# A transposed copy of y made on TensorE instead of loaded, one broadcast load split in two, and new orders for every engine

## The chip, the cores and the metric

The kernel runs on the 8 cores of one Trainium2 chip, one batch element to a core, without any exchange between cores. The metric is the device time of the slowest core in microseconds. The time before is 57.59 us, the median of three runs (56.87 to 59.49).

## The reference, cut to what matters

A core computes two transformer blocks one after the other on its x [112, 256] and its context y [375, 256], all in float32.

```
block 0:  h   = layernorm(x, g1, b1);  sa = causal_attention(h @ Wqkv, 16 heads) @ Wproj
          r   = x + sa + b_proj
          xq  = layernorm(r, g2, b2);  ys = layernorm(y, g2, b2)
          r   = r + attention(xq @ Wq2, ys @ Wk2, ys @ Wv2, 16 heads) @ Wproj2 + b_ed
          r   = r + relu(layernorm(x, g3, b3) @ W1 + b1) @ W2 + b2
block 1:  q, k, v = r @ Wq.T + bq, y @ Wk.T + bk, y @ Wv.T + bv
          out = softmax(where(mask == 0, -1e9, q @ k.T)) @ v + r
```

Two readings of y matter here. Block 0 needs the transpose of the *normalized* y. Block 1 needs the transpose of the *raw* y, for its k (one head, all 256 channels) and its v.

## The kernel before, in words

Every engine runs one straight list of steps. PE_ORDER, ACT_ORDER and DVE_ORDER at the top of the file are these lists, and each engine's function (`@block.tensor`, `@block.scalar`, `@block.vector`) walks its list in order; nothing overtakes within an engine. A step of PE names its PSUM bank behind the @. A bank holds one tile at a time: PE waits until ACT or DVE has evicted the tile before (`emptied_b`), and ACT or DVE waits until PE has filled it (`filled_b`). Which of ACT and DVE evicts a tile is told by the list in which its name stands. POOL computes the layer norms' reciprocal roots (line 309), the normalized y (line 328) and xb = x + b_proj (line 332), in the order of its code. SP issues all large loads in the order of its code (lines 276 to 292), on one queue.

The steps in the order of PE:

- `warm` and `sa_hide`: matmuls of 512 columns on a tile of zeros. `warm` writes nothing that is used; `sa_hide` opens the accumulation of a score bank. Both run before x has been normalized.
- `cols` transposes the packed bias and gain vectors. `x_T 0`, `x_T 1` transpose the normalized x (line 704); ACT and DVE then write x1T (for the attention) and x3T (for the feed-forward net). `pad` builds the padding mask, `sa_m` writes it into the four score banks.
- `k`, `q`, `sa_s`, `v`: projections and scores of the self-attention. `sa_max`, `sa_sub`, `sa_exp`, `sa_exps`: its softmax. `sa_t` transposes the probabilities, `sa_pv` multiplies by v, `sa_R` transposes the reciprocals of the sums, `sa_half` and `sa_proj` are the output projection.
- `k1 0`, `k1 1` (line 673 on PE, yT_sb and wkT_sb): block 1's k, early, from raw yT. `v1` (line 678, wvT_sb): its v, late.
- `y_T` transposes the normalized y, and `k2`, `v2` project it. `ffn_up` (line 673, x3T and w_sb, eight of them) and `ffn_d` (line 820) are the feed-forward net.
- `ln2_stats`, `ln2_hat`, `ln2_T` (line 773): residual (it needs xb, so b_proj), second layer norm, its transpose; then `q2`.
- `x_s n r` (line 833): the 16 score tiles of the cross-attention, each followed by `x_max` on DVE and `x_exp` on ACT. `x_t` (line 842): 48 transposes of the probabilities in 12 tiles. `x_pv`, `x_half`, `x_proj`, `pre_T`, `r2`: the rest of block 0.
- `q1`, `l1_s`, `l1_max`, `l1_exp`, `l1_t`, `l1_out`: block 1.

Raw yT comes from HBM as a second, host-transposed copy of y (`yT`, 384 KB a core); b_proj and b_v come together as one row of 2 KB, broadcast to 112 partitions (`rows`, 224 KB).

Of the kernel before, what the change touches and what calls it, by code (L numbers as in the profile page):

```python
# [38 lines left out]
def steps(text):  # L39
# [12 lines left out]
    v2 1 @0, x_s 1 3 @2, x_s 1 0 @4, x_s 1 1 @1, x_s 1 2 @5, ffn_up 6 @6, q2 1 @3, v2 2 @7, x_s 0 1 @0, x_s 0 0 @6,
    x_s 0 3 @1, x_s 3 2 @3, ffn_up 3 @4, ffn_d 0 @5, ffn_d 1, ffn_d 2, x_s 2 3 @2, x_s 2 0 @7, x_s 2 1 @4,
    x_s 0 2 @3, ffn_d 3, ffn_d 4, ffn_d 5, x_s 3 3 @6, x_s 2 2 @1, x_s 3 1 @0, x_s 3 0 @2, x_t 1 0 @4, ffn_d 6,
    ffn_d 7, x_t 0 0 @7, x_t 0 1 @3, x_t 2 2 @1, x_t 0 2 @4, x_t 2 1 @5, x_t 2 0 @2, x_t 1 2 @0, x_t 3 0 @6,
    x_t 1 1 @3, x_t 3 1 @1, x_t 3 2 @0, pre_T 0 @2, x_R 1 @6, x_R 0 @7, x_pv 0 0 @4, x_pv 0 1, x_pv 0 2,
# [3 lines left out]
    """)  # L60
ACT_ORDER = steps("""
    x_T 0, sa_m 2, sa_m 0, sa_m 3, q 0, k 1, q 1, sa_exps 3, sa_exp 1, sa_exp 2, sa_exp 0, sa_t 1, sa_t 3, sa_t 0,
    sa_t 2, y_T 1, ffn_up 0, k1 1, sa_R 0, sa_R 1, ffn_up 1, ffn_up 5, k2 0, ffn_up 7, k2 1, v2 0, x_exp 1 1, q2 1,
    x_exp 1 0, x_exp 1 2, x_exp 1 3, v2 2, x_exp 3 2, x_exp 0 0, x_exp 0 3, x_exp 0 1, x_exp 2 3, x_exp 2 1,
    x_exp 2 0, x_exp 0 2, x_exp 2 2, x_t 1 0, x_exp 3 0, x_exp 3 1, x_exp 3 3, x_t 1 2, x_t 2 0, x_t 0 0, x_t 1 1,
    x_t 3 1, pre_T 0, q1 1, v1 0, l1_exp, v1 2, l1_t 0, l1_t 1
    """)
DVE_ORDER = steps("""
    x_stats, identb, padb, cols, x_hat, pad, x_T 1, sa_m 1, k 0, y_stats, sa_max 1, sa_max 3, sa_sub 1, sa_max 2,
    sa_max 0, sa_sub 2, sa_sub 0, v, sa_sum 1, sa_sum 0, sa_rec 0, sa_sum 2, ffn_up 4, sa_rec 1, k1 0, sa_mul 0,  # L70
    sa_mul 1, y_T 0, ln2_stats, ln2_hat, ln2_T 0, ln2_T 1, ffn_up 2, q2 0, v2 1, x_max 1 1, ffn_up 6, x_max 1 0,
    x_max 1 2, x_max 1 3, x_max 3 2, ffn_up 3, x_max 0 0, x_max 0 3, x_max 0 1, x_max 2 3, x_max 2 1, x_max 0 2,
    x_max 2 0, x_max 2 2, x_max 3 0, x_max 3 3, x_max 3 1, pre2, x_rec 0, x_t 0 1, x_t 2 2, x_rec 1, x_t 3 0,
    x_t 0 2, x_t 2 1, x_R 0, x_t 3 2, x_R 1, x_mul 0, x_mul 1, pre_T 1, r2, q1 0, l1_max, l1_rec, v1 1, l1_r2,
    l1_out 0, l1_out 1
# [876 lines left out]
```

## Time and profile before

| | us |
|---|---|
| median of three runs | 57.59 (56.87 to 59.49) |
| the profiled execution | 57.58 |
| its span (core 2, the slowest) | 55.7 |
| spans of the other cores | 54.8 to 55.7 |
| PE busy | 50.7 |
| DVE, ACT, POOL busy | 34.8, 29.2, 10.7 |
| PE's first real transpose to its last matmul, core 2 | 6.20 to 53.30 |

The span runs from the first to the last instruction of a core. A timeline row gives the start, the time to the end of the last of the merged instructions, and in brackets the idle time of the engine ahead of it with what ended it. A matmul's own duration contains a latency that overlaps with the next one, so what a group of matmuls costs PE is read from its start to the start of the row behind it.

### The profile page before, as it was taken

The page shows a single profiled execution, that of the slowest core. Times are in us where ns is not written, and L with a number is a line of the kernel's source. Part 1 is how long each engine was busy: PE and PEld are TensorE (multiplying, and loading weights), DVE is VectorE, ACT ScalarE, POOL GpSimd, SP SyncE. Part 2 cuts the span into 40 slices and gives each one's busy share as a digit, 9 for nine tenths or more (in the row PEclk, how much of TensorE's full clock was granted, in tenths as well). Part 3 has the DMA queues.
Part 4 walks back from the last instruction along what each step waited for, and adds up shares of the span by engine and source line. Part 5 has one row for each costly group of instructions (what it writes and reads, how often), then busy time and mean ns, then how long its engine had stood idle before and what let it go on. Part 6 is the DMA issues. An engine that isn't in the chain of part 4 may idle for free.

```text
span 55.7 us, 1356 instructions; the slowest of 8 cores (54.8 to 55.7 us)
## 1 busy us (share of the span) xinstructions
PE 50.7 (91%) x442; PEld 36.8 (66%) x442; DVE 34.8 (62%) x101; ACT 29.2 (52%) x89; POOL 10.7 (19%) x30
## 2 busy tenths in 40 slices
...
GB/s 0 158 140 243 224 320 309 324 306 281 329 353 306 326 291 275 227 106 21 0 12 0 6 0 0 0 0 0 0 0 12 0 0 0 0 0 0 12 41 41
DMA packets 2706, 6.49 MB, mean 117 GB/s; under 512 B 320, under 2 KB 796, under 8 KB 2444
## 3 DMA queue, kind: packets, MB, share of 16 engines
...
HBM read 6.29 MB, written 0.11 MB: 115 GB/s over the span
## 4 chain that ended last, share of the span: by engine, by line
PE 50%; DMA 25%; SPq 10%; DVE 4%; issue 3%; POOL 2%; ACT 1%; DVEq 0%; POOLq 0%
DMA brow<-rows 25%; SPq L271 10%; PE banks L678 10%; PE banks L842 9%; PE banks L820 7%; PE banks L833 6%; PE banks L852 4%; PE banks L673 4%; PE banks L898 3%; PE banks L878 3%; PE banks L863 2%; PE banks L779 2%; POOL xb L332 1%; POOL rstd L309 1%; DVE rhat L593 1%
## 5 line engine op out<-in xcount | busy, mean ns | idle before, releaser
L418 ACT ACTIVATE prob<-banks,mx_x 112x375 f32<-112x375 f32 x16 | 9.0, 575 | 2.3 <-DVE mx_x L600 1.9
L600 DVE TENSOR_REDUCE mx_x<-banks 112x1 f32<-112x375 f32 x16 | 7.8, 539 | 1.8 <-PE banks L833 1.8
L673 PEld LDWEIGHTS banks<-x3T,w_sb 128*128 128x128 f32 x32 | 4.2, 191 | 1.7 <-issue 1.1
L673 PE MATMUL banks<-x3T,w_sb 128*128 128x112 f32 x32 | 5.0, 284 | 0.2 <-issue 0.2
L842 PEld LDWEIGHTS banks<-identf,prob 112*128 112x128 f32 x48 | 4.7, 141 | 0.7 <-ACT prob L418 0.5
L842 PE MATMUL banks<-identf,prob 112*128 112x112 f32 x48 | 5.0, 260 | 0.0
L691 PE MATMUL banks<-warm 128*128 128x512 bf16 x7 | 3.8, 630 | 1.2 <-DVE warm L471 1.2
L820 PE MATMUL banks<-w_sb,hT 128*112 128x256 f32 x16 | 4.0, 385 | 0.0
L576 DVE COPY prob2T<-banks 128x448 f32<-128x448 f32 x6 | 3.4, 616 | 0.4 <-PE banks L842 0.4
L328 POOL TENSOR_SCALAR yhat<-y_in,rstd,shift 128x256 f32<-128x256 f32 x3 | 3.6, 1223 | 0.1
L309 POOL TENSOR_TENSOR rstd<-veps,half 112x1 f32<-112x1 f32 (+1 forms) x3 | 2.0, 670 | 8.3 <-DVE veps L465 8.3
L833 PE MATMUL banks<-k2T,qT_x 32*112 32x375 f32 x32 | 3.6, 518 | 0.0
L418 ACT ACTIVATION_READ_ACCUMULATOR prob<-banks,mx_x 112x1 f32 x16 | 3.3, 204 | 0.0
L820 PEld LDWEIGHTS banks<-w_sb,hT 128*112 128x112 f32 x16 | 2.6, 177 | 0.9 <-issue 0.5
L678 PE MATMUL banks<-wkv_sb,xsT 128*128 128x256 f32 x12 | 3.2, 388 | 0.0
L421 ACT COPY prob2T<-banks 128x448 f32<-128x448 f32 x6 | 2.8, 551 | 0.6 <-PE banks L842 0.6
L678 PE MATMUL banks<-wvT_sb,yT_sb 128*128 128x256 f32 x12 | 2.9, 381 | 0.0
L673 PE MATMUL banks<-yT_sb,wkT_sb 128*128 128x375 f32 x8 | 2.8, 487 | 0.2 <-DMA wkT_sb<-wkT 0.2
L373 ACT ACTIVATE k2T<-banks,keep 128x375 f32<-128x375 f32 x2 | 1.2, 578 | 3.3 <-PE banks L673 3.3
L436 ACT ACTIVATE q1T<-banks,chan 128x112 f32<-128x112 f32 x1 | 0.4, 353 | 4.6 <-PE banks L673 4.6
L673 PE MATMUL banks<-xsT,wkv_sb 128*128 128x375 f32 x8 | 2.7, 480 | 0.0
L852 PE MATMUL banks<-prob2T,v2z 128*32 128x112 f32 x96 | 2.5, 260 | 0.0
...
## 6 DMA issues: line engine op xcount, KB each, us to landing
...
wq_sb<-wq SPq DMA_DIRECT2D x3, 256.0 KB, 11.2
wproj_sb<-wproj SPq DMA_DIRECT2D x2, 256.0 KB, 13.9
...
y_in<-y SPq DMA_DIRECT2D x1, 384.0 KB, 6.3
yT_sb<-yT SPq DMA_DIRECT2D x1, 384.0 KB, 7.6
wk_sb<-wk SPq DMA_DIRECT2D x1, 256.0 KB, 3.0
wv_sb<-wv SPq DMA_DIRECT2D x1, 256.0 KB, 6.9
```

The costliest lines, as they stand in the source:

```text
L271: sp.dma_start(dst, src).then_inc(loaded[name], 16)
L328: pool.tensor_scalar(yhat[:, j, :], y_in[:, j, :], rstd[:, 2 + j:3 + j], shift[:, j:j + 1], ALU.mult, ALU.subtract).then_inc(yhat_set, 1)
L418: act.activation(prob2[:, h, 0:J], tile(t)[0:T, 0:J], ACT.Exp, bias=mx["x"][:, h:h + 1], accum_out=sums["x"][:, h:h + 1]).then_inc(emptied ...
L576: dve.tensor_copy(prob2T[:, n, r, :, :], tile(s)[:, 0:NR * T].rearrange("p (q t) -> p q t", q=NR))\
L600: dve.tensor_reduce(mx["x"][:, h:h + 1], tile(f"x_s {n} {r}")[0:T, 0:J], AX.X, ALU.max, negate=True)\
L673: last = mm(t, wt[:, c, c0:c0 + P], rhs[:, c, :], start=(c == 0), stop=(c == CC - 1))
L678: last = mm(t, src[c], wt[:, c, c0:c0 + width], start=(c == 0), stop=(c == CC - 1))
L691: mm(banks[:, b, :], warm[:, 0:P], warm[:, :], start=True, stop=True)
L820: last = mm(of_bank("ffn_d 0")[0:T, 0:C], hT[:, n, :], w2[:, n, :], start=(n == 0), stop=(n == FC - 1))
L833: mm(of_bank(s)[0:T, 0:J], qT["x"][rows_r, c, :], k2T[rows_r, b, c, :], start=True, stop=True)\
L842: last = tr(t[:, T * i:T * i + T], prob2[:, h, P * r:P * r + P], identf[0:T, 0:T])
L852: last = mm(t[W * i:W * i + W, 0:T], v2z[:, r, b, P * c + W * i:P * c + W * i + W], prob2T[:, n, r, i, :], start=(b == r == 0), stop=(b == ...
```

## The change

Five things are changed.

1. The load of `yT` is gone. New steps `y_raw 0` and `y_raw 1` on PE transpose the loaded y (three 128x128 blocks each) into a PSUM bank, and ACT copies each bank to yT. k1 and v1 wait for these copies instead of for the load.
2. `rows` becomes two loads, `bproj` and `bv`, of 112 KB each on chip.
3. The loads are issued in another order: w_kv2, wproj and wvT move up, wq1 too, wq2 and `bv` down.
4. All three order lists and all banks are new. x_T 1 and x_T 0 stand side by side, ahead of pad; two of the 512-column matmuls stand behind them or are gone from ahead of them; seven `ffn_up` instead of six stand ahead of ln2_T.
5. ln2_T moves from DVE to ACT, ahead of k2 0 there. A 512-column `warm` stands between l1_t 0 and l1_t 1.

The start of PE's list, before. `warm` is the zero tile; the first of the rows behind cols_in that are not warm are the transposes of the normalized x.

```order
L691 MATMUL banks<-warm 128x512 x3
L720 MATMUL banks<-warm 128x512
L691 MATMUL banks<-warm 128x512
L696 MATMUL banks<-identf,cols_in 128x28
...
L691 MATMUL banks<-warm 128x512 x2
L720 MATMUL banks<-warm 128x512 x2
...
L704 MATMUL banks<-identf,xhat 128x112
L700 MATMUL banks<-padb,onesb 112x112
...
L710 MATMUL banks<-x1T,wk_sb 128x112 x2
...
L731 MATMUL banks<-kT_sa,qT_sa 112x112 x16
L678 MATMUL banks<-wv_sb,x1T 112x256 x2
L673 MATMUL banks<-yT_sb,wkT_sb 128x375 x4
```

and the same place now:

```order
L696 MATMUL banks<-warm 128x512 x4
L725 MATMUL banks<-warm 128x512 x3
L701 MATMUL banks<-identf,cols_in 128x28
L696 MATMUL banks<-warm 128x512 x2
L709 MATMUL banks<-identf,xhat 128x112 x2
L705 MATMUL banks<-padb,onesb 112x112
L725 MATMUL banks<-warm 128x512
L715 MATMUL banks<-x1T,wk_sb 128x112 x4
...
L736 MATMUL banks<-kT_sa,qT_sa 112x112 x16
L791 MATMUL banks<-identf,y_in 128x128 x6
L683 MATMUL banks<-wv_sb,x1T 112x256 x2
L678 MATMUL banks<-yT_sb,wkT_sb 128x375 x4
```

Nine of the 512-column matmuls stand ahead of the first transpose of x, where eleven stood; one more stands behind pad; and the six transposes of raw y stand between the scores (line 736) and v.

SP's queue, before:

```order
L271 DMA y_in<-y 128x768
L271 DMA wv_sb<-wv 128x512
L271 DMA yT_sb<-yT 128x768
L271 DMA wkT_sb<-wkT 128x512
L271 DMA w_sb<-w 128x2048
L271 DMA wq_sb<-wq 128x512
L271 DMA wproj_sb<-wproj 128x512
L271 DMA wkv_sb<-wkv 128x1024
L271 DMA brow<-rows 112x512
```

and now:

```order
L272 DMA y_in<-y 128x768
L272 DMA wv_sb<-wv 128x512
L272 DMA wkT_sb<-wkT 128x512
L272 DMA w_sb<-w 128x2048
L272 DMA wkv_sb<-wkv 128x1024
L272 DMA wproj_sb<-wproj 128x512
L272 DMA wvT_sb<-wvT 128x512
L272 DMA bproj_sb<-bproj 112x256
L272 DMA wq_sb<-wq 128x512 x2
```

yT (384 KB) no longer stands ahead of wkT, and ahead of b_proj stand 3568 KB where 3952 KB stood ahead of `rows`.

ACT's list around the second layer norm, before (xsT is y_T's eviction, k1T is k1's, hT is a `ffn_up`'s, k2T is k2's):

```order
L396 ACTIVATE xsT<-banks,chan 128x384
L424 ACTIVATE hT<-banks,chan 128x112
L393 ACTIVATE k1T<-banks,chan 128x375
L413 COPY recT_sa<-banks 128x112 x2
L424 ACTIVATE hT<-banks,chan 128x112 x2
L373 ACTIVATE k2T<-banks,keep 128x375
L374 ACTIVATE k2T<-banks,keep 128x375
L424 ACTIVATE hT<-banks,chan 128x112
L373 ACTIVATE k2T<-banks,keep 128x375
L374 ACTIVATE k2T<-banks,keep 128x375
L389 COPY v2z<-banks 128x8x16 x2
L418 ACTIVATE prob,sums_x<-banks,mx_x 112x375
```

and now (xqT is ln2_T's eviction, qT_x is q2's):

```order
L399 ACTIVATE xsT<-banks,chan 128x384
L354 ACTIVATE xqT<-banks,chan 128x112 x2
L374 ACTIVATE k2T<-banks,keep 128x375
L375 ACTIVATE k2T<-banks,keep 128x375
L427 ACTIVATE hT<-banks,chan 128x112
L377 ACTIVATE qT_x<-banks 128x112
L374 ACTIVATE k2T<-banks,keep 128x375
L375 ACTIVATE k2T<-banks,keep 128x375
L427 ACTIVATE hT<-banks,chan 128x112
L421 ACTIVATE prob,sums_x<-banks,mx_x 112x375 x3
```

k2 0 is now queued behind ln2_T, and q2 0 behind k2 0 and one `ffn_up`.

The diff, cut to its core (of the order lists only the ends, the rest reads as nothing):

```diff
 PE_ORDER = steps("""
-    warm 1 3 @0, warm 1 4 @1, warm 1 2 @2, sa_hide 0 @3, warm 1 1 @4, cols @5, sa_hide 3 @6, warm 1 7 @7,
-    warm 1 6 @0, sa_hide 2 @1, sa_hide 1 @2, warm 1 5 @4, x_T 0 @7, pad @0, x_T 1 @4, k 0 @5, q 0 @0, k 1 @7,
+    warm 1 2 @0, warm 1 4 @1, warm 1 1 @2, warm 1 6 @3, sa_hide 3 @4, sa_hide 1 @5, sa_hide 2 @6, cols @7,
+    warm 1 3 @0, warm 1 5 @1, x_T 1 @2, x_T 0 @3, pad @0, sa_hide 0 @7, k 0 @1, k 1 @2, q 0 @3, q 1 @0, sa_s,
+    y_raw 1 @1, y_raw 0 @3, v @0, k1 1 @2, k1 0 @1, sa_t 3 @3, sa_t 1 @5, sa_t 0 @4, ffn_up 5 @7, ffn_up 2 @2,
...
+    warm 1 7 @4, l1_t 1 @7, l1_out 0 @6, l1_out 1 @1
...
-            load_weight("yT", yT, yT_d)
             load_weight("wkT", wkT, wkT_d)
             load_weight("w1", w1, w1_d)
+            load_weight("wkv2", wkv2, wkv2_d)
+            load_weight("wproj", wproj, wproj_d)
+            load_weight("wvT", wvT, wvT_d)
+            load("bproj", bproj[:, :], bproj_d.to_broadcast([T, C]))
+            load_weight("wq1", wq1, wq1_d)
             load_weight("wq2", wq2, wq2_d)
-            load_weight("wproj", wproj, wproj_d)
-            load_weight("wkv2", wkv2, wkv2_d)
-            load("rows", brow[:, :, :].rearrange("p n c -> p (n c)"), rows.to_broadcast([T, 2 * C]))
             load_weight("w2", w2, w2_d)
             load("mask", mk_in[:, :], mask)
-            load_weight("wvT", wvT, wvT_d)
             load_weight("wproj2", wproj2, wproj2_d)
-            load_weight("wq1", wq1, wq1_d)
+            load("bv", bv[:, :], bv_d.to_broadcast([T, C]))
...
+                if kind == "y_raw":
+                    act.copy(yT[:, n, :], tile(s)[:, 0:JP]).then_inc(emptied[BANK[s]], 1)
...
+                if kind == "y_raw":
+                    t = into(s)
+                    pe.wait_ge(ident_set, 1)
+                    pe.wait_ge(loaded["y"], 16)
+                    for j in range(NJ):
+                        last = tr(t[:, P * j:P * j + P], y_in[:, j, P * n:P * n + P], identf[:, :])
+                    last.then_inc(filled[BANK[s]], 1)
...
                 if kind == "k1":
                     t = into(s)
-                    pe.wait_ge(loaded["yT"], 16)
+                    for c in range(CC):
+                        after(pe, f"y_raw {c}")
                     pe.wait_ge(loaded["wkT"], 16)
```

## Rows read from the trace of the kernel before

**Rows 1.** The page: busy time and share of the span, by engine.

```profile
PE 50.7 (91%) x442; PEld 36.8 (66%) x442; DVE 34.8 (62%) x101; ACT 29.2 (52%) x89; POOL 10.7 (19%) x30
```

**Rows 2.** Spans and granted clock of two cores.

```profile
core 2: 55.7 us, clock 1.000
...
core 6: 55.7 us, clock 1.000
```

**Rows 3.** Chain that ended last, core 2: start, us, what.

```profile
6.88 13.72 DMA brow<-rows
...
22.00 0.43 DVE res L588
```

**Rows 4.** Timeline of PE, core 2: start, us, instructions, idle before.

```profile
4.92 1.06 PE L720 MATMUL banks<-warm 128*128 128x512 bf16 x2
...
6.20 0.38 PE L704 MATMUL banks<-identf,xhat 112*128 112x112 f32 x1
...
7.28 0.71 PE L710 MATMUL banks<-x1T,wk_sb 128*128 128x112 f32 x4 [0.26 <-ACT x1T L353]
...
10.31 1.12 PE L678 MATMUL banks<-wv_sb,x1T 128*112 128x256 f32 x4
11.61 2.76 PE L673 MATMUL banks<-yT_sb,wkT_sb 128*128 128x375 f32 x8 [0.18 <-DMA wkT_sb<-wkT]
...
16.62 0.82 PE L785 MATMUL banks<-identf,yhat 128*128 128x128 f32 x6
17.27 0.60 PE L673 MATMUL banks<-x3T,w_sb 128*128 128x112 f32 x4
17.80 0.97 PE L752 MATMUL banks<-probT,vz 112*32 112x112 f32 x32
...
24.57 0.41 PE L773 MATMUL banks<-identf,rhat 112*128 112x112 f32 x2 [0.21 <-DVE rhat L593]
24.93 1.10 PE L678 MATMUL banks<-wkv_sb,xsT 128*128 128x256 f32 x4
25.87 0.59 PE L779 MATMUL banks<-xqT,wq_sb 128*128 128x112 f32 x4
...
51.77 1.53 PE L898 MATMUL banks<-v,p1T 128*112 128x128 f32 x12 [0.43 <-ACT p1T L447]
```

**Rows 5.** Timeline of PE, core 6.

```profile
12.56 2.76 PE L673 MATMUL banks<-yT_sb,wkT_sb 128*128 128x375 f32 x8 [1.57 <-DMA wkT_sb<-wkT]
...
24.73 0.36 PE L773 MATMUL banks<-identf,rhat 112*128 112x112 f32 x2
```

**Rows 6.** Timeline of PE, core 4: the same two matmuls as the first row of rows 4.

```profile
4.63 0.59 PE L720 MATMUL banks<-warm 128*128 128x512 bf16 x2
```

**Rows 7.** Timeline of DVE, core 2.

```profile
5.01 0.41 DVE L481 TENSOR_SCALAR xhat<-x_in,mv,rstd 112x256 f32<-112x256 f32 x1
```

**Rows 8.** Timeline of ACT, core 2.

```profile
6.69 0.44 ACT L353 ACTIVATE x1T<-banks,chan 128x112 f32<-128x112 f32 x1 [3.50 <-PE banks L704]
...
11.69 0.35 ACT L406 ACTIVATE prob<-banks,mx_sa 112x112 f32<-112x112 f32 x1 [2.02 <-DVE mx_sa L538]
...
17.67 0.69 ACT L396 ACTIVATE xsT<-banks,chan 128x384 f32<-128x384 f32 x1
...
24.41 0.57 ACT L373 ACTIVATE k2T<-banks,keep 128x375 f32<-128x375 f32 x1 [3.28 <-PE banks L673]
```

**Rows 9.** DMA issues of core 6: KB, us from the issue's start to landing.

```profile
yT_sb<-yT SPq DMA_DIRECT2D x1, 384.0 KB, 7.6
...
wv_sb<-wv SPq DMA_DIRECT2D x1, 256.0 KB, 6.7
```

**Rows 10.** Timeline of SP's queue, core 6: start and us of an issue.

```profile
2.58 0.43 SPq L271 DMA_DIRECT2D wv_sb<-wv  x1
3.05 0.43 SPq L271 DMA_DIRECT2D yT_sb<-yT  x1
```

**Rows 11.** Chain that ended last, core 6.

```profile
3.52 8.90 DMA wkT_sb<-wkT
```

More of the change, by code:

```diff
@@ L52 @@
[L52 to L56, printed above, removed]
@@ new lines @@
+    ffn_up 1 @0, ffn_up 7 @6, sa_t 2 @3, ffn_up 3 @5, sa_R 0 @4, sa_pv 0 @2, sa_pv 1, sa_pv 2 @1, sa_pv 3,
+    ffn_up 4 @3, sa_R 1 @0, y_T 0 @4, y_T 1 @6, sa_half @2, sa_proj, ffn_up 0 @0, k2 0 @1, k2 1 @6, ln2_T 0 @4,
+    ln2_T 1 @2, v2 2 @5, q2 0 @0, v2 0 @4, x_s 1 3 @2, x_s 1 0 @5, x_s 1 1 @1, x_s 1 2 @7, q2 1 @0, v2 1 @4,
+    x_s 0 1 @6, x_s 2 0 @3, x_s 0 2 @0, x_s 0 3 @2, ffn_up 6 @1, ffn_d 0 @7, ffn_d 1, ffn_d 2, x_s 0 0 @4,
+    x_s 3 2 @5, x_s 2 1 @0, x_s 2 3 @1, ffn_d 3, ffn_d 4, ffn_d 5, x_s 3 3 @2, x_s 3 1 @6, x_s 3 0 @3, x_s 2 2 @4,
@@ L60 @@
     """)
 ACT_ORDER = steps("""
[L62 to L66, printed above, removed]
+    x_T 0, sa_m 0, sa_m 1, sa_m 3, q 1, y_raw 1, y_raw 0, sa_exps 3, sa_exp 1, sa_exp 0, k1 1, sa_t 3, sa_t 1,
@@ L67 @@
+    sa_t 0, sa_exp 2, ffn_up 2, k1 0, sa_t 2, ffn_up 1, ffn_up 7, y_T 1, ln2_T 0, ln2_T 1, k2 0, ffn_up 5, q2 0,
+    k2 1, ffn_up 4, x_exp 1 3, x_exp 1 1, x_exp 1 2, v2 1, x_exp 1 0, x_exp 0 2, x_exp 0 3, x_exp 0 1, x_exp 2 0,
+    x_exp 0 0, x_exp 3 2, x_exp 2 1, x_exp 2 3, x_exp 3 3, x_exp 3 1, x_exp 2 2, x_exp 3 0, x_t 1 0, x_t 1 1,
+    x_t 0 2, x_t 2 0, x_t 1 2, x_t 2 1, x_t 3 0, pre_T 1, x_R 0, pre_T 0, l1_exp, v1 1, l1_t 0
     """)
 DVE_ORDER = steps("""
-    x_stats, identb, padb, cols, x_hat, pad, x_T 1, sa_m 1, k 0, y_stats, sa_max 1, sa_max 3, sa_sub 1, sa_max 2,
@@ L70 @@
[L70 to L74, printed above, removed]
@@ L75 @@
-    l1_out 0, l1_out 1
+    identb, x_stats, cols, x_hat, padb, x_T 1, pad, sa_m 2, k 0, q 0, k 1, y_stats, sa_max 1, sa_max 3, sa_max 0,
+    sa_sub 1, sa_sub 0, sa_max 2, sa_sum 1, v, sa_sub 2, sa_sum 0, sa_rec 0, sa_sum 2, sa_rec 1, sa_R 0, sa_mul 0,
+    sa_R 1, sa_mul 1, y_T 0, ln2_stats, ffn_up 3, ln2_hat, ffn_up 0, v2 2, v2 0, x_max 1 3, x_max 1 1, q2 1,
+    x_max 1 2, x_max 1 0, x_max 0 2, x_max 0 3, x_max 0 1, ffn_up 6, x_max 2 0, x_max 0 0, x_max 3 2, x_max 2 1,
+    x_max 2 3, x_max 3 3, x_max 3 1, x_max 2 2, x_max 3 0, pre2, x_rec 0, x_t 0 1, x_rec 1, x_t 0 0, x_t 2 2,
@@ L76 @@
+    x_t 3 1, x_R 1, x_t 3 2, x_mul 0, x_mul 1, r2, q1 0, q1 1, l1_max, v1 2, l1_r2, v1 0, l1_rec, l1_t 1, l1_out 0,
+    l1_out 1
     """)
@@ L118, in build_program @@
     cols = given("cols", [NVEC, P])
-    rows = given("rows", [1, 2 * C])
+    bproj_d = given("bproj", [1, C])
+    bv_d = given("bv", [1, C])
     wk_d = given("wk", [P, CC * C])
@@ L151, in build_program @@
         ffb1 = chan_all[:, 10 * CC:NVEC]
-        brow = sb("brow", [T, 2, C])
+        bproj = sb("bproj_sb", [T, C])
+        bv = sb("bv_sb", [T, C])
         wk = sb("wk_sb", [P, CC, C])
@@ L229, in build_program @@
         emptied = [sem(f"emptied_{b}") for b in range(8)]
-        LOADS = ("x", "cols", "pad", "yT", "wkT", "wk", "wq", "y", "wkv2", "wv", "wproj", "rows", "wq1", "wvT", "wq2", "w1", "w2",
+        LOADS = ("x", "cols", "pad", "wkT", "wk", "wq", "y", "wkv2", "wv", "wproj", "bproj", "bv", "wq1", "wvT", "wq2", "w1", "w2",
                  "wproj2", "mask")
@@ L330, in _ @@
             pool.wait_ge(loaded["x"], 16)
-            pool.wait_ge(loaded["rows"], 16)
-            pool.tensor_tensor(xb[:, :], x_in[:, :], brow[:, 0, :], ALU.add).then_inc(xb_set, 1)
+            pool.wait_ge(loaded["bproj"], 16)
+            pool.tensor_tensor(xb[:, :], x_in[:, :], bproj[:, :], ALU.add).then_inc(xb_set, 1)
             after(pool, "cols")
@@ L780, in _ @@
                     last.then_inc(filled[BANK[s]], 1)
+                if kind == "y_raw":
+                    t = into(s)
[4 more added lines that the diff above has]
+                    last.then_inc(filled[BANK[s]], 1)
                 if kind == "y_T":
@@ L805, in _ @@
                     t = into(s)
-                    pe.wait_ge(loaded["yT"], 16)
+                    for c in range(CC):
+                        after(pe, f"y_raw {c}")
                     pe.wait_ge(loaded["wkT"], 16)
@@ L924 @@
             L1_xattn_bq, L1_xattn_bk, L0_xattn_ed_bproj, L0_xattn_ff_b2, L0_xattn_ff_b1)], axis=1).T),
-        "rows": np.concatenate([np.asarray(L0_xattn_sa_bproj), np.asarray(L1_xattn_bv)])[None],
+        "bproj": np.asarray(L0_xattn_sa_bproj)[None],
+        "bv": np.asarray(L1_xattn_bv)[None],
         "wq": by_chunk(wqkv[:, 0:C]),
```

17 lines of the change are left out of this document (7 added, 10 removed).

## The prediction

> **What bounds the kernel now.** I read the page first: PE is busy for 91% of the span, DVE for 62%, ACT for 52% [rows 1]. Then the cores: the two slowest, 2 and 6, have the same span of 55.7 us at a full granted clock [rows 2]. The profiled execution took 57.58 us, so 1.88 us lie outside the span, and it stands level with the median of 57.59. Then PE's timelines, where the reader is to see three things.
>
> First, PE hardly ever waits, and where it does it is early. From the transposes of the second layer norm (ln2_T, 24.57 on core 2) on, PE runs without a gap until the last matmuls, where it waits 0.43 for the last softmax copy [rows 4].
>
> Second, the two slowest cores lose time in different places ahead of ln2_T. Core 6 starts k1 only at 12.56, after 1.57 us of waiting for wkT, and then needs 24.73 - 12.56 = 12.17 us to ln2_T without any wait [rows 5]. Core 2 starts k1 at 11.61, having waited 0.18, but needs 12.96 us for the same list. Its extra 0.79 us is waiting in small pieces; 0.21 of it is shown ahead of ln2_T, for rhat [rows 4]. That one hangs on b_proj: the broadcast landed at 6.88 + 13.72 = 20.60, and the residual started only at 22.00 [rows 3].
>
> Third, the start: x was normalized at 5.01 + 0.41 = 5.42 on core 2 [rows 7], and its first transpose began at 6.20 [rows 4]. In between PE worked off its own filler of 512 columns, two of which take 5.78 - 4.92 = 0.86 us (the next matmul follows at the end of the pair's slots, 0.43 each). So the bound is PE's own list, plus about 0.8 us of filler at its start and 0.8 to 1.6 us of early waits for loads.
>
> **The change, part by part.**
>
> *Start.* Nine filler matmuls instead of eleven stand ahead of x_T: 2 x 0.43 = 0.86 earlier gives 5.34, but x is normalized only at 5.42, so I take 5.5. The first transpose is now x_T 1; x_T 0, which ACT waits for, comes one transpose later, between 0.25 and 0.38 us (the latter is one transpose alone [rows 4]); I take 0.25, as they are issued back to back. From x_T 0 to the first k matmul it is 7.28 - 6.20 = 1.08 us, of which ACT's first eviction, started at 6.69, is the larger part [rows 4, 8]. So k starts at 5.5 + 0.25 + 1.08 = 6.83, 0.45 earlier. The filler behind pad (0.43) and pad itself lie in the wait for ACT and cost nothing; if that wait were gone they would cost 0.6.
>
> *y_raw.* Six transposes of 128x128. The trace has six of the same shape, of normalized y: 17.27 - 16.62 = 0.65 us from the first to the row behind [rows 4]. They stand on PE's path, so +0.65. Their two evictions on ACT (about 0.69 each, the row of the same shape) fall where ACT sat idle for 2.02 us ahead of its softmax [rows 8]; the second one ends some 0.8 us behind the last transpose, and v stands between (0.94 us, the four matmuls of the same shape at 24.93 to 25.87 [rows 4]). So k1 doesn't wait for them, or for 0.1. If ACT's wait were gone, its softmax would be 1.2 us later. The Trainium skill ("TensorE: Matmul & The Clock Gate", Part 4) gives about 275 ns for a 128x128 transpose in a kernel's context. The rows' duration of one agrees, but in a row of them starts are 0.11 apart; by 275 ns each the six would cost 1.65 instead of 0.65 us, and the sum below would be 57.6.
>
> *k1.* From k to v it was 10.31 - 7.28 = 3.03 us [rows 4]. With y_raw and v, k1 can start at 6.83 + 3.03 + 0.65 + 0.94 = 11.45. Has wkT landed? On core 6 it landed at 3.52 + 8.90 = 12.42 [rows 11]. yT in front of it landed at 3.05 + 7.6 = 10.65, wv in front of that at 2.58 + 6.7 = 9.28 [rows 9, 10]. Without yT the queue is 10.65 - 9.28 = 1.37 us ahead, so wkT lands at about 11.05, ahead of PE. y itself stands two loads ahead of yT and is there before the scores end. So k1 starts at 11.45 on both cores: 0.16 earlier on core 2, 1.11 on core 6.
>
> *k1 to ln2_T.* Core 6's 12.17 is PE's time without waits [rows 5]. One more `ffn_up` stands here: 17.80 - 17.27 = 0.53 [rows 4]. I get 12.70, and ln2_T at 24.15 on both cores, against 24.57 and 24.73. This takes core 2's small waits as gone. What covers them: all loads behind yT come 384 KB earlier, and b_proj has 3568 KB ahead of it instead of 3952, and half the bytes. Splitting it adds one issue of some 0.4 us (as for the loads in [rows 10]) on SP, where yT's is dropped; bv is last and needed only by the last softmax. wq2, moved down behind wvT, bproj and wq1, has 3936 KB ahead of it, about what `rows` had when it landed at 20.60; it is needed at 25. If the small waits stay as they are on core 2, ln2_T is at 24.9; that is the upper bound.
>
> *ln2_T to the end.* Core 2 took 55.7 - 24.57 = 31.13 us. One `ffn_up` fewer: 30.60. Here two things are only bounded. ln2_T and q2 0 are now evicted by ACT, with k2 0 and one `ffn_up` between them. Before, k2 0 started on ACT at 24.41, as the first thing after 3.28 idle [rows 8]; now it is queued behind two evictions of about 0.4. Counted from ln2_T: 0.33 latency, 0.8 for ln2_T, 1.0 for k2 0 (twice 0.57, a little overlapped), 0.3 and 0.3 more make 2.7 us until q2 0 is there. PE reaches the first x_s after ln2_T (0.36), v2 (0.94), q2 (0.53, as a `ffn_up` of the same shape, or a little less) and v2 (0.94), 2.7 to 2.8 us [rows 4]. That is level: between nothing and 0.5 us of stall. I take nothing, as everything behind has more room. The filler between l1_t 0 and l1_t 1 is 0.22 to 0.43 us and lies in the 0.43 that PE waited there; l1_t 1 now goes to DVE beside ACT. I take nothing, bounds -0.1 and +0.3.
>
> *Sum.* 24.15 + 30.60 = 54.75 us of span, plus 1.88: **56.6 us**, 1.0 below before. By kinds: -0.45 start, +0.65 y_raw, -0.36 less waiting (and gaps) ahead of k1, -0.79 small waits; the `ffn_up` that moved cancels. On core 6 it gives 24.15 + 30.97 - 0.53 + 1.88 = 56.5.
>
> **The rivals.**
>
> *A wait takes the place of the removed one (57.1).* ACT's queue behind ln2_T makes PE wait 0.5 us ahead of the first x_s. For it: the two counts above are level, and each eviction there is queued. Against it: ACT's x_exp starts have slack, for ACT had idled ahead of k2 0.
>
> *More than that (56.0).* The start of k is bounded by ACT's eviction. If x_T 1, x_T 0 and pad run at the pace that core 4 shows, and ACT and DVE share the tail's copies, 0.3 at the start and 0.3 at the end go too. For it: on core 4 the same pair of fillers takes 0.59 to its end instead of 1.06 [rows 6]; against it: core 2, the slowest, shows the slow pace until x_T.
>
> *Slower: the clock rises later (58.9).* The granted clock reads 1.00 on these cores [rows 2], but a 512-column bf16 matmul takes 0.43 us on core 2 from 4.92 on, the pace of 1.2 GHz, and half of it on core 4 from 4.63 on, the pace of 2.4 GHz [rows 4, 6]. Ahead of both stands the same gapless list of fillers, so the rise comes at a time that a core doesn't choose by its work alone. The change takes two fillers out of that stretch and has PE wait for ACT between x_T and k. If k, q, the scores, y_raw and v (3.03 + 0.65 + 0.94 = 4.6 us at full pace) run at half pace, each microsecond of them costs another. The kernel is slower than before from 1.0 us on, and by over 2% from 2.2 on; half of the stretch, 2.3 us, gives 56.6 + 2.3 = 58.9. Against it: the nine that are left still fill PE up to 5.4, and the wait is 0.4. The Trainium skill ("TensorE: Matmul & The Clock Gate", Part 1) describes these two levels and says that the gate follows how busy PE has been; the rows agree on the levels.
>
> *It does not do what it says.* If PE were bound on core 2 by evictions and not by loads, the 0.79 would stay: 57.4. It shares the first rival's chance.
>
> **How the numbers follow.** Forecast 0.48, a wait in its place or unchanged small waits 0.28, more than that 0.16, slower clock 0.08. The predicted time is the first. Its own range is 56.1 to 57.1, by the bounds 0.5 up and 0.4 down. To leave out 2 in 10, the range takes in the first rival with its upper bound and most of the second: 55.8 to 57.8. Two percent, about what a measurement of this kernel can tell from no change, is 1.15 us, so faster means under 56.44: all of the 56.0 case and some two fifths of the forecast, 0.16 + 0.21 = 0.37. Slower means over 58.74: half of the clock case and a rest for stalls that I can't see, 0.08. The same is left with 0.55.
>
> **What would show it.** k1's first matmul near 11.45 on every core with no wait for wkT; x_T 1 at about 5.5; the six y_raw transposes in 0.65 between the scores and v; ln2_T near 24.15 with no wait for rhat; the first x_s 2.7 behind it; 30.6 us from ln2_T to the end. It is wrong if PE's timeline has gaps of over 0.3 us between k1 and x_pv, or if k's matmuls run at half pace.

## The result, and the profile after

The changed kernel takes 58.42 us (median of four runs, 58.40 to 58.46), beside 57.48 for the kernel before in the same series (four runs, 56.87 to 59.49). The ratio is 1.020, with a 95% interval of 1.012 to 1.028: slower, though the interval leaves open whether by 2%, against a forecast of 56.6 and outside its range of 55.8 to 57.8. A second series gave 58.33 (58.26 to 58.35) against 57.48, ratio 1.014 (1.007 to 1.021).

The cores come first. The spans of two of them in the profiled execution (58.46 us), to be read against [rows 2]:

```profile
core 2: 55.0 us, clock 1.000
...
core 5: 56.7 us, clock 1.000
```

The six others lie between 54.4 and 55.2. So seven cores lie at 54.4 to 55.2, where the eight of before lay at 54.8 to 55.7, and one is 1.5 us behind the slowest of the seven, at the same granted clock of 1.000. The page of that core shows PE busier, not idler, than in [rows 1]:

```profile
PE 52.7 (93%) x448; PEld 39.0 (69%) x448; DVE 36.9 (65%) x104; ACT 30.3 (53%) x88; POOL 10.7 (19%) x30
```

PE has 2.0 us more busy time, with six instructions more. A wait would have lowered the share. The timeline of PE on core 5 shows where most of the time is (start, us, instructions, idle before), beside [rows 4]:

```profile
6.30 0.61 PE L725 MATMUL banks<-warm 128*128 128x512 bf16 x1
6.79 2.02 PE L715 MATMUL banks<-x1T,wk_sb 128*128 128x112 f32 x8
8.61 1.91 PE L715 MATMUL banks<-x1T,wq_sb 128*128 128x112 f32 x8
10.45 1.08 PE L736 MATMUL banks<-kT_sa,qT_sa 32*112 32x112 f32 x32
11.46 0.88 PE L791 MATMUL banks<-identf,y_in 128*128 128x128 f32 x6
12.18 1.03 PE L683 MATMUL banks<-wv_sb,x1T 128*112 128x256 f32 x4
13.04 0.84 PE L678 MATMUL banks<-yT_sb,wkT_sb 128*128 128x375 f32 x2
```

The same stretch on core 2:

```profile
5.35 0.58 PE L709 MATMUL banks<-identf,xhat 112*128 112x112 f32 x2
...
6.13 0.50 PE L725 MATMUL banks<-warm 128*128 128x512 bf16 x1
6.62 1.11 PE L715 MATMUL banks<-x1T,wk_sb 128*128 128x112 f32 x8
7.58 1.06 PE L715 MATMUL banks<-x1T,wq_sb 128*128 128x112 f32 x8
8.75 1.05 PE L736 MATMUL banks<-kT_sa,qT_sa 32*112 32x112 f32 x32
9.73 0.88 PE L791 MATMUL banks<-identf,y_in 128*128 128x128 f32 x6
10.44 1.03 PE L683 MATMUL banks<-wv_sb,x1T 128*112 128x256 f32 x4
11.31 2.41 PE L678 MATMUL banks<-yT_sb,wkT_sb 128*128 128x375 f32 x7
```

No row of either has a wait. On core 2, k and q (eight matmuls each) take 8.75 - 6.62 = 2.13 us; on core 5 they take 10.45 - 6.79 = 3.66. From the scores on, both cores need the same: 1.01 and 0.98 for the scores, 0.72 and 0.71 for y_raw, 0.86 and 0.87 for v. Core 5 ran k and q at the pace of 1.2 GHz and reached that of 2.4 GHz only at about 10.4. The filler in front tells it already: the 512-column matmul behind pad took 0.61 us there, the duration of one at 1.2 GHz. The wait for wkT of [rows 5] is gone on every core.

Later stretches, on core 2 of the changed kernel. The second layer norm and the first group of cross-attention scores on PE:

```profile
23.86 0.36 PE L778 MATMUL banks<-identf,rhat 112*128 112x112 f32 x2
...
26.37 1.22 PE L847 MATMUL banks<-k2T,qT_x 32*112 32x375 f32 x8
27.52 0.70 PE L784 MATMUL banks<-xqT,wq_sb 128*128 128x112 f32 x4
```

and the eviction of q2 0 by ACT, for which the forecast had weighed a wait:

```profile
25.98 0.29 ACT L377 ACTIVATE qT_x<-banks 128x112 f32<-128x112 f32 x1
```

From ln2_T to the end it is 55.0 - 23.86 = 31.14 us, where 30.60 was forecast. 0.32 of the 0.54 lies in the first x_s group: 27.52 - 26.37 = 1.15 us to the row behind it. In the kernel before, on core 2, it was 28.10 - 27.27 = 0.83:

```profile
27.27 0.90 PE L833 MATMUL banks<-k2T,qT_x 32*112 32x375 f32 x8
28.10 0.70 PE L673 MATMUL banks<-x3T,w_sb 128*128 128x112 f32 x4
...
41.48 0.26 PE L826 MATMUL banks<-identf,pre 112*128 112x112 f32 x1
```

The last of these rows is pre_T 0, the first of two transposes of `pre`. It stands behind the last transpose of probabilities, and the next row starts at 41.57, 0.09 later. In the changed kernel the first of the two is pre_T 1. It stands between transposes of probabilities, and the next row starts 0.34 later, so it costs another 0.25:

```profile
37.77 0.29 PE L840 MATMUL banks<-identf,pre 112*128 112x112 f32 x1
38.11 2.49 PE L856 MATMUL banks<-identf,prob 112*128 112x112 f32 x24
...
50.34 0.38 PE L696 MATMUL banks<-warm 128*128 128x512 bf16 x1
...
51.03 1.21 PE L912 MATMUL banks<-v,p1T 128*112 128x128 f32 x9 [0.21 <-ACT p1T L450]
```

The last two rows are the filler of the tail, 0.22 to the row behind it, and the wait for ACT, 0.21: together the 0.43 that [rows 4] has at this place.

Runs in which a core or a whole die fell behind the kernel's other executions are left out of the ratios below, but the counts of late cores take in every run.

### The profile page after: what moved, and what is told of

Its sections match the earlier page's. It is cut to its first block, busy times and chain, and to the rows that moved or that the text cites. A ratio compares the mean times of both kernels' runs of the same rounds, so it can differ in the third digit from the quotient of the medians.

```text
span 56.7 us, 1377 instructions; the slowest of 8 cores (54.4 to 56.7 us)
## 1 busy us (share of the span) xinstructions
PE 52.7 (93%) x448; PEld 39.0 (69%) x448; DVE 36.9 (65%) x104; ACT 30.3 (53%) x88; POOL 10.7 (19%) x30
## 4 chain that ended last, share of the span: by engine, by line
PE 93%; DVE 1%; issue 1%; ACT 1%
PE banks L678 17%; PE banks L683 11%; PE banks L856 9%; PE banks L847 6%; PE banks L834 6%; PE banks L715 6%; PE banks L696 5%; PE banks L866 4%; PE banks L725 3%; PE banks L912 3%; PE banks L747 3%; PE banks L892 3%; PE banks L877 2%; PE banks L784 2%; PE banks L736 2%; PE banks L757 2%
## 5 line engine op out<-in xcount | busy, mean ns | idle before, releaser
L678 PE MATMUL banks<-x3T,w_sb 128*128 128x112 f32 x32 | 4.5, 280 | 0.0
L696 PE MATMUL banks<-warm 128*128 128x512 bf16 x7 | 3.3, 590 | 1.2 <-DVE warm L474 1.2
L446 ACT ACTIVATE l1p<-banks,l1neg 112x375 f32<-112x375 f32 x1 | 0.6, 575 | 4.5 <-DVE l1neg L626 4.5
L354 ACT ACTIVATE xqT<-banks,chan 128x112 f32<-128x112 f32 x2 | 0.8, 443 | 3.3 <-PE banks L778 3.3
```

The source lines that it names most:

```text
L678: last = mm(t, wt[:, c, c0:c0 + P], rhs[:, c, :], start=(c == 0), stop=(c == CC - 1))
L696: mm(banks[:, b, :], warm[:, 0:P], warm[:, :], start=True, stop=True)
```

## The experiments

Two questions were open. Is it the clock on one core that makes the kernel slower, and what in the change lets it rise late? And where do the 0.5 us from ln2_T to the end come from? A core is called late here when its span is over 56.2 us at full granted clock; of the changed kernel's 64 spans in two series none lies between 55.2 and 56.5.

**The changed kernel once more.**

> The changed kernel once more, on the chip of the next three and beside the kernel before. Theory 1 (nine fillers leave one core or more with a late clock in nearly every run): at least one core at 56.4 to 57 us of span in nearly every run, about one in five or six cores, the others at 54.4 to 55.2, time 58.4. If the first four runs were an accident, most runs stand at 57.0.

58.33 us. Each of the four runs had one late core (56.5 or 56.6), the others lay at 54.5 to 55.2. With the first series that makes 10 late of 64, at least one in every run, on five different core numbers; so it belongs to no single core. Two cores of this run are a clean pair. Core 5, then core 6:

```profile
6.13 0.61 PE L725 MATMUL banks<-warm 128*128 128x512 bf16 x1
6.62 2.02 PE L715 MATMUL banks<-x1T,wk_sb 128*128 128x112 f32 x8
```

```profile
6.10 0.39 PE L725 MATMUL banks<-warm 128*128 128x512 bf16 x1
6.62 1.12 PE L715 MATMUL banks<-x1T,wk_sb 128*128 128x112 f32 x8
```

Up to 5.86 the rows of PE on the two cores agree to 0.01 us. Then core 6's filler takes 0.39 and its k 1.12 us, core 5's 0.61 and 2.02. The same work started at the same times, and the clock rose on one and not on the other.

**How many fillers stand ahead of x_T: eleven, ten, eight.** Three kernels differ from the changed one only in this:

```
- warm 1 3 @0, warm 1 5 @1, x_T 1 @2, x_T 0 @3           (nine, the changed kernel)
+ warm 1 3 @0, warm 1 5 @1, warm 1 8 @2, warm 1 9 @3, x_T 1 @2, x_T 0 @3    (eleven)
+ warm 1 3 @0, warm 1 5 @1, warm 1 8 @2, x_T 1 @2, x_T 0 @3                 (ten)
+ warm 1 3 @0, x_T 1 @2, x_T 0 @3                                           (eight)
```

> The changed kernel with two more 512-column fillers ahead of x_T (eleven, as before). Theory 1 (the thin opening makes one core or more keep the slow pace until about 10.4 us): no core with k and q at the slow pace, so no core above 56 us of span; x_T comes 0.4 to 0.8 us later on most cores, spans 54.9 to 55.5, time about 57.1. Theory 2 (the new load order or the other engines' work decides it, not PE's opening): some core still at 56.5 or more plus the delay, time 58.4 to 59. Theory 3 (chance, any kernel has such cores): the same number of cores above 56 us as in the changed kernel, 6 in 32.

> The changed kernel with one filler more ahead of x_T (ten). Theory 1 (fillers ahead of x_T decide whether the clock rises in time on every core): fewer late cores than the 6 in 32 of nine fillers, 0 to 2 in 32, so the time is 57.4 in runs without one and 58.8 in runs with one. Rival (eleven fillers helped by another way, for instance by moving x_T behind the loads' busiest stretch): late cores as with nine.

> The changed kernel with one filler fewer ahead of x_T (eight). Theory 1: more late cores than 6 in 32, at least one in every run, time 58.3 to 58.6, since most cores start x_T no earlier (x is normalized at 5.0 to 5.4). Rival: late cores as with nine, 6 in 32.

Eleven: 57.78 us, ratio 1.007 (1.002 to 1.011); no core at full granted clock was over 55.9 in its ten runs, nor in ten more of the kernel with eleven further down. Ten: 57.23, ratio 0.997 (0.993 to 1.001), with one late core in two of ten runs. Eight: 59.16 (58.50 to 59.76, no ratio), with 1, 3, 3 and 3 late cores in its runs. The span counts too few here, as x_T starts at 5.20: in the run with one, cores 2, 5 and 6 end at 56.1 and 56.2, and their k and q take 3.43 to 3.44 us, as on the core at 56.8. So cores that rise late go from three to four a run (eight fillers) over 1.25 (nine) to one in every five runs (ten) and none (eleven). The price of eleven is seen on core 5, the slowest at full clock (55.8), where nothing rises before x_T but everything has by k:

```profile
4.52 1.89 PE L696 MATMUL banks<-warm 128*128 128x512 bf16 x4
...
7.47 1.12 PE L715 MATMUL banks<-x1T,wk_sb 128*128 128x112 f32 x8 [0.16 <-ACT x1T L354]
```

k starts at 7.47, 0.7 us later than on the late core of the changed kernel, and then takes 1.12 us instead of 2.02. With eight fillers the late rise looks as in the changed kernel; core 5:

```profile
6.52 2.02 PE L715 MATMUL banks<-x1T,wk_sb 128*128 128x112 f32 x8
...
9.96 1.05 PE L736 MATMUL banks<-kT_sa,qT_sa 32*112 32x112 f32 x32
```

k and q take 3.44 us together, 0.22 less than on the late core of the changed kernel: the last matmuls of q already run at full pace, from about 9.5 on. In every trace the clock has risen either by about 7.4 us (6.3 in the changed kernel) or not before about 9.4; nothing lies between.

Ten makes a late core rare, but does not exclude it: over all kernels with ten fillers it is 5 of 54 executions, each with one core at 56.6 to 57.0. One of the five was profiled (cols behind the fifth filler, below): on its core 3, at 56.7, k starts at 7.35 and the scores at 10.79, again 3.44 us later.

**The new opening alone, in the kernel before.** Nine fillers ahead of x_T 1, x_T 0, pad and one filler, everything else as before:

```
- cols, sa_hide 3, warm 1 7, warm 1 6, sa_hide 2, sa_hide 1, warm 1 5, x_T 0, pad, x_T 1, k 0
+ sa_hide 3, sa_hide 2, sa_hide 1, cols, warm 1 7, warm 1 6, x_T 1, x_T 0, pad, sa_hide 0, k 0
```

> The kernel before with the changed opening alone (nine fillers, cols behind the seventh, x_T 1, x_T 0, pad, sa_hide 0); loads, lists behind k and banks as before. Theory 1: k and q start 0.4 us earlier on most cores, but in nearly every run one core keeps the slow pace through them, and its span is 56.8 to 57.4: time 58.7 to 59.3. Theory 2: no core above 56, time 57.2 to 57.5. Theory 3: as the kernel before.

57.44 us, ratio 1.003 (0.998 to 1.008): no difference. But the clock rose late here too. Core 3, then core 4:

```profile
7.01 1.17 PE L710 MATMUL banks<-x1T,wk_sb 128*128 128x112 f32 x4
...
10.55 1.08 PE L731 MATMUL banks<-kT_sa,qT_sa 32*112 32x112 f32 x32
...
12.52 1.42 PE L673 MATMUL banks<-yT_sb,wkT_sb 128*128 128x375 f32 x4
```

```profile
8.49 1.11 PE L731 MATMUL banks<-kT_sa,qT_sa 32*112 32x112 f32 x32
...
11.04 2.76 PE L673 MATMUL banks<-yT_sb,wkT_sb 128*128 128x375 f32 x8 [0.39 <-DMA wkT_sb<-wkT]
```

Core 3 has k and q at half pace until 10.55, two us behind core 4, and starts k1 at 12.52 without a wait; core 4 waits 0.39 for wkT. Their spans are 55.5 and 54.5. Core 5 rose late too (k and q take 3.41 us) and ends at 55.5 as well, and k1 starts at up to 12.1 on other cores that rose early, of which the slowest ends at 55.2. The kernel before cannot start k1 before wkT lands, at 11.0 to 12.6 on the cores that wait for it, so most of a late rise is hidden behind that load: a late core ends 0.3 us behind the slowest early one, not 1.5. The change took the load's wait away, and with it the cover. Cores over 56.2 are not absent, though: two of the ten runs had one at 56.9, and six of 79 runs of the kernel before had one at 56.3 to 57.0. None of these was profiled, so what they are is not shown.

**The opening of before, in the changed kernel.**

```
- cols @7, warm 1 3, warm 1 5, x_T 1, x_T 0, pad, sa_hide 0, k 0, k 1
+ cols @7, sa_hide 1, warm 1 3, warm 1 5, sa_hide 2, sa_hide 0, warm 1 8, x_T 0, pad, x_T 1, k 0, k 1
```

> The changed kernel with the opening of before: cols behind the fifth filler, eleven fillers, all four sa_hide ahead of x_T, x_T 0, pad, x_T 1. Theory 1: as e1, no core above 56 us, time about 57.2. Theory 2: a core above 56.5, time 58.4 or more. Theory 3: 6 in 32 cores above 56.

58.19 us, ratio 1.013 (1.006 to 1.020). No core of the profiled run had k and q at half pace throughout (k took up to 1.4 us), but spans were 55.1 to 56.5: another loss had come in, and a span over 56.2 is no mark of a late rise in this kernel. Core 2:

```profile
9.99 1.05 PE L736 MATMUL banks<-kT_sa,qT_sa 32*112 32x112 f32 x32 [0.45 <-ACT banks L432]
```

The scores wait 0.45 us. The changed ACT list puts three mask writes ahead of q 1's eviction. Here ACT first waits 0.57 us for the mask itself, which DVE writes, and ends them at 9.63; in the changed kernel they start at 6.75 without a wait. So an opening and ACT's list belong together; this kernel's trace has no rise as late as 9.4, but does not tell what the old order is worth.

**Two more fillers, but behind pad.**

```
- pad @0, sa_hide 0 @7, k 0 @1
+ pad @0, sa_hide 0 @7, warm 1 8 @1, warm 1 9 @1, k 0 @1
```

> The changed kernel with two more fillers behind pad and sa_hide 0, in the place where PE waits for ACT. Theory 1, if it is the thin piece between x_T and k that counts: no core above 56, spans 54.8 to 55.5 as x_T is not delayed and the fillers cost 0.2 to 0.6 us beyond the wait, time 57.0. If it is the fillers ahead of x_T that count, some core is still slow, time 58.6 to 59. Theory 2: time 58.6 to 59 as well.

58.89 us; the ratio of 1.027 (1.017 to 1.036) rests on the profiled run alone. Core 5:

```profile
7.62 1.89 PE L715 MATMUL banks<-x1T,wk_sb 128*128 128x112 f32 x8
9.30 1.62 PE L715 MATMUL banks<-x1T,wq_sb 128*128 128x112 f32 x8
10.93 1.05 PE L736 MATMUL banks<-kT_sa,qT_sa 32*112 32x112 f32 x32
```

The number of 512-column matmuls is that of the kernel with eleven, and PE is as gapless, yet k and q still take 1.68 + 1.63 us, and there are late cores in three of four runs. Fillers ahead of the transposes of x brought the early rise, the same number in all with two of them behind pad did not. Each filler ahead also starts x_T and k later; which of the two counts, the work or the delay, these runs don't separate.

**yT loaded again.** y_raw is out, yT is loaded between wv and wkT as before, all else is the changed kernel:

```
- y_raw 1 @1, y_raw 0 @3, v @0, k1 1 @2
+ v @0, k1 1 @2
+ load_weight("yT", yT, yT_d)
```

> The changed kernel without y_raw: yT is loaded again, between wv and wkT; the thin opening and all else stay. Theory A (in the kernel before, a core whose clock rises late is hidden, since k1 waits for wkT until 11.4 to 12.5 anyway; the change took that cover away): late cores start k1 at about 12.4 instead of 13.04 and the others at 11.4 to 12.4, so the late ones stand at 56.0 and the others at 54.5 to 55.6: time 57.9, about 0.5 below the changed kernel. Theory B (late cores cost the same wherever k1's operands come from): late cores at 56.6 or more, time 58.4. If y_raw were free, the others would stand where they stood, 54.9; if it costs its 0.7 on PE's path, minus the wait for wkT that comes back, they move by -0.3 to +0.5.

58.26 us (57.91 to 59.24), ratio 1.013 (1.001 to 1.024). No core of its profiled run was late, and so the trace shows the transposes' worth on cores that rose early. Core 2:

```profile
11.52 1.81 PE L680 MATMUL banks<-yT_sb,wkT_sb 128*128 128x375 f32 x5 [0.80 <-DMA wkT_sb<-wkT]
```

PE waits 0.80 for wkT. The spans have a median of 55.5 us and reach 56.0, those of the changed kernel's early cores have 54.9 and reach 55.2. Loading yT instead of making it costs 0.6: this part of the change is a gain, as forecast. The run was also meant to test the cover, as a late core should end at 56.0 here. It doesn't settle that: two runs stand at 57.9, but two have cores at 56.7, 56.3 and 57.4, and none of these was profiled. That a wait for a load hides a late rise is shown by the two late cores of the kernel before with the new opening, not here.

**ln2_T and q2 0 evicted by DVE.** With eleven fillers, so that no core is late:

```
- ACT:  y_T 1, ln2_T 0, ln2_T 1, k2 0, ffn_up 5, q2 0, k2 1
+ ACT:  y_T 1, k2 0, ffn_up 5, k2 1
- DVE:  ln2_hat, ffn_up 0, v2 2, v2 0
+ DVE:  ln2_hat, ln2_T 0, ln2_T 1, ffn_up 0, q2 0, v2 2, v2 0
```

> e1 (eleven fillers ahead) with ln2_T 0, ln2_T 1 and q2 0 evicted by DVE as in the kernel before, so that k2 0 is first on ACT. If the 0.3 to 0.5 us that the changed kernel loses behind ln2_T come from ACT's queue, the first four x_s take 0.83 instead of 1.16 and the spans fall by 0.3 to 0.45 against e1: 54.6 to 55.4, time 57.2. If they come from the banks or from the other orders, the spans stay as in e1 and the time is 57.6.

57.72 us, ratio 1.004 (1.000 to 1.007), no gain over 57.78. That looks like the end of the theory on ACT's queue, but the edit brought losses of its own. PE's rows on core 4 first, then DVE's:

```profile
26.01 0.70 PE L784 MATMUL banks<-xqT,wq_sb 128*128 128x112 f32 x4
...
27.52 1.03 PE L847 MATMUL banks<-k2T,qT_x 32*112 32x375 f32 x8
```

```profile
25.63 0.33 DVE L601 TENSOR_SCALAR hT<-banks,chan 128x112 f32<-128x112 f32 x1
...
26.94 0.48 DVE L641 COPY v2z<-banks 128x128 f32<-128x128 f32 x2
```

q2 0 writes the bank of ffn_up 0 (both are @0 in the tables), and the eviction of ffn_up 0, now behind two of ln2_T on DVE, ends at 25.96. So q2 0 starts 1.29 us behind ln2_T (24.72), where with eleven fillers alone it was 1.11, and the x_s group starts 2.80 behind it instead of 2.52. The group itself is shorter, 0.96 instead of 1.15, but not 0.83. v2 2, whose bank (@5) the second matmul of the group writes, is evicted only at 27.42, 0.10 ahead; that this is the remaining 0.13 is my reading. The experiment did not separate what it was meant to.

**pre_T 1 behind the last x_R, ten fillers.**

```
- x_t 1 1 @6, pre_T 1 @4, x_t 2 0 @7
+ x_t 1 1 @6, x_t 2 0 @7
- x_R 1 @5, x_pv 0 0 @1
+ x_R 1 @5, pre_T 1 @4, x_pv 0 0 @1
```

> e6 (ten fillers ahead of x_T) with pre_T 1 moved behind x_R 1, out of the x_t stretch, where the changed kernel takes 0.34 us for it and the kernel before 0.1. If PE waits there for pre2 through pre_T alone, the spans fall by 0.2: time 57.0. If x_t 2 0, which needs the same bank 7, or the last x_exp holds PE as well, they fall by 0.1 or less: time 57.1 to 57.2.

56.92 us (56.76 to 56.99), against 57.23 with pre_T 1 where the change had put it: 0.31 less. PE on core 0:

```profile
40.82 0.26 PE L840 MATMUL banks<-identf,pre 112*128 112x112 f32 x1
41.01 2.51 PE L866 MATMUL banks<-prob2T,v2z 128*32 128x112 f32 x96
```

pre_T 1 starts 0.09 us behind the row ahead of it (40.73). The 0.19 from it to the next row is no cost of its own: in the changed kernel the same step stands behind x_R (40.91 to 41.10 on core 2). So it costs 0.09 again instead of 0.34, and from ln2_T to the end it is 30.8 us instead of 31.1. A repeat of this kernel beside the next one:

> The same kernel with ten fillers and the late pre_T a second time, beside the one with the split ln2_T on the same chip. Theory: 56.9 again, no core late, the first x_s group 1.16 from its start to the next row. If its lead over before (0.9897) was luck of one series, it would come out at 57.2 or above.

It gave 56.99, ratio 0.994 (0.992 to 0.997), after 0.990 (0.985 to 0.994) the first time. Two variants of it gained nothing: x_T 0 ahead of x_T 1 gave 56.94, and cols behind the fifth filler 57.14, with one late core in two of ten runs.

> e9 with x_T 0 ahead of x_T 1, as in the kernel before, so that ACT, which takes longer for its eviction than DVE, starts first. If ACT's eviction of x_T 0 releases k, k starts 0.2 us earlier and all spans fall by 0.2 against e9. If DVE's eviction of x_T 1 or PE's filler behind pad is level with it, less than 0.1.

> e9 with cols behind the fifth filler, as in the kernel before, and five fillers between cols and x_T instead of three. If it is PE's thin work (cols among it) late in the opening that makes a core late, late cores get rarer than e6's 2 in 80 or stay at none; the time of runs without one is e9's. If the number of fillers alone counts, nothing changes.

**ln2_T split over ACT and DVE.** The last kernel with one more edit, free of the losses of the kernel with ln2_T on DVE:

```
- ACT:  y_T 1, ln2_T 0, ln2_T 1, k2 0
+ ACT:  y_T 1, ln2_T 0, k2 0
- DVE:  ffn_up 0, v2 2, v2 0
+ DVE:  ffn_up 0, ln2_T 1, v2 2, v2 0
```

> The kernel with ten fillers and the late pre_T, with one more edit: ln2_T 1 is evicted by DVE, idle there, instead of by ACT, ahead of v2 2; ln2_T 0 stays on ACT. Theory: in the changed kernel q2 0 leaves ACT's queue at 26.27, 0.10 ahead of the first x_s, and the group's eight matmuls then start one behind the other from 26.4 to 27.1, where before they started four by four at 27.3 and 27.7 behind a q2 0 that was there 0.5 earlier; that is the 0.33 us by which the first group is longer (1.16 against 0.83). With 0.39 less in ACT's queue q2 0 is there by about 25.9 and the group takes 0.83 to 0.9: 0.25 to 0.3 less from ln2_T to the end (30.6 to 30.7), spans of 54.5 to 54.9 at most, 56.6 to 56.7 in all. Rival, that the length of the first group has nothing to do with q2 0 (as the kernel with both ln2_T on DVE seemed to say, where the group still took 0.96 to its next row): the group stays at 1.16 and the time at 56.9.

56.67 us (56.66 to 56.70), ratio 0.990 (0.986 to 0.993), 0.3 less than the repeat above, which ran beside it. PE on core 4, then ACT:

```profile
24.29 0.36 PE L778 MATMUL banks<-identf,rhat 112*128 112x112 f32 x2
...
26.80 0.90 PE L847 MATMUL banks<-k2T,qT_x 32*112 32x375 f32 x8
27.62 0.70 PE L784 MATMUL banks<-xqT,wq_sb 128*128 128x112 f32 x4
```

```profile
26.08 0.28 ACT L377 ACTIVATE qT_x<-banks 128x112 f32<-128x112 f32 x1
```

q2 0 is there at 26.36, 0.44 ahead of the group instead of 0.10, and the group takes 0.82. From ln2_T to the end it is 54.9 - 24.29 = 30.61 us. How a group can be 0.32 longer without a wait ahead of it is seen in its single matmuls. The view of one source line, over the first 0.4 us of the group, in the kernel before (core 2), in the changed kernel (core 2) and in this one (core 4); "x4" counts the matmuls in the stretch, and the last numbers are the first and the last start:

```profile
L833 PE MATMUL banks<-k2T,qT_x x4: 535/564/565, 27.3 to 27.3; 32*112 32x375 f32 x4
```

```profile
L847 PE MATMUL banks<-k2T,qT_x x3: 535/535/564, 26.4 to 26.6; 32*112 32x375 f32 x3
```

```profile
L847 PE MATMUL banks<-k2T,qT_x x4: 546/564/565, 26.8 to 26.8; 32*112 32x375 f32 x4
```

Before, four matmuls, each on its own 32 rows of the array, start together at 27.3. In the changed kernel they start one by one, three of them in 0.3 us. With q2 0 there 0.44 ahead the four start together again, at 26.8. In all three the group follows v2 without a break. The loads of the group's weights (qT_x, the output of q2 0) tell the same: eight of them start at 27.3 to 27.4 before, six at 26.4 to 26.7 in the changed kernel, eight at 26.8 to 26.9 here. The Trainium skill ("TensorEngine Tiling (Array Packing)", Key Properties) says that different tiles can load weights and multiply in parallel; the common starts agree with it. That the late q2 0, and nothing else in ACT's queue, staggers the loads is my reading; shown is that one eviction less ahead of it brings the common start back.

## Why the prediction was wrong, point by point

The forecast's own sum against core 5, the late one, of the profiled run, with core 2 beside it:

| step | forecast | core 5 | core 2 |
|---|---|---|---|
| k starts | 6.83 | 6.79 | 6.62 |
| k to y_raw (k, q, scores) | 3.03 | 4.67 | 3.11 |
| y_raw | 0.65 | 0.72 | 0.71 |
| v | 0.94 | 0.86 | 0.87 |
| k1 starts | 11.45 | 13.04 | 11.31 |
| k1 to ln2_T | 12.70 | 12.56 | 12.55 |
| ln2_T to the end | 30.60 | 31.10 | 31.14 |
| span | 54.75 | 56.7 | 55.0 |

Outside the span 1.76 us lie instead of 1.88. The differences on core 5 add up to +1.64 in k, q and scores, +0.50 from ln2_T to the end, and small terms of +0.07, -0.08, -0.14 and -0.04: 1.95 in the span and 1.83 in the time.

**The failed step is the rival of the clock, taken at 0.08.** The prediction named it ("the clock rises later"), with its place and the two paces, and set it aside with "the nine that are left still fill PE up to 5.4, and the wait is 0.4". Both halves of this were true, and neither decided. In the sum it is the term of 3.03 us from k through the scores, taken at full pace on all cores: on the late core it measured 4.67. With nine fillers the clock rose by about 6.3 on most cores and only at about 10.4 on one in six. The price was put at 2.3 us, for half of a stretch of 4.6 us at half pace; it was 1.6 on the late core. Its chance was the error. It was thought of as a chance for one core, where the time is that of the slowest of eight: one late core in six means one in nearly every run (here in 8 of 8). And the same prediction had the other half in its hand, that two fillers less are taken out of the stretch in which the rise comes.

**A cover was taken away and not priced.** The prediction read the wait for wkT as a loss to be recovered. It was also what hid a late rise; the kernel before with the new opening has two late cores in its profiled run, and its time is that of the kernel before.

**The load.** Right: wkT does not hold up k1 any more on any core, y_raw cost 0.71 for 0.65, and k1 started at 11.31 for 11.45 where the clock had risen. The Trainium skill's figure ("TensorE: Matmul & The Clock Gate", Part 4), about 275 ns for a 128x128 transpose (there measured in bf16), would as an estimate have made it 1.65; in a row of six in float32 they cost 0.12 each.

**k1 to ln2_T.** Right, 12.56 for 12.70: ln2_T has no wait for rhat. xb = x + b_proj starts at 17.9 on core 2, where it started at 20.74, so the split broadcast and the new load order together do what was expected; which of them does it was not separated. ln2_T came at 23.86 on core 2 for 24.15.

**ln2_T to the end: a loss from ACT's queue, but not as the first rival had it.** The term of 30.60 was mis-sized by 0.50 to 0.54. The prediction counted ACT's queue and PE to 2.7 us both, called it level, and took nothing from a bound of 0.5. Measured were 2.41 and 2.51: q2 0 was there 0.10 ahead, PE did not wait ahead of the group as the rival said, and yet the group lost 0.32 in staggered starts. The remainder is pre_T 1 in a new place, a moved step that the prediction did not cost at all: 0.25.

**The baseline.** The two slowest cores of one execution were taken as what the change must improve. But the median core of the kernel before was at 55.0 already in the 18 runs compared of a later series, the slowest core of a run at 55.55 on average. Cores of the changed kernel that rose early sit at 54.9, so what the change gave there is 0.1 on the median, and some 0.5 on the slowest.

**What stays open.** Why, of two cores with the same rows up to 5.86, one rises and the other does not; how late rises can be excluded altogether; what makes a filler count ahead of x_T and not behind pad; and what the cores are that fell behind without being profiled, in the kernel before (up to 57.0) and with eight fillers (57.7 to 58.0), which one late rise of 1.6 us does not explain.

The version that beats both kernels is the changed one with three edits: one filler more ahead of x_T, pre_T 1 behind the last x_R, and ln2_T 1 evicted by DVE. It takes 56.67 us, 1.0% less than before (ratio 0.990, under the 2% that counts as faster here) and some 3% less than the changed kernel, about what the prediction had asked of the change itself.
